# Attention heads as 32-row and 32-column strips of the matmul array in a four-layer graph network, steps reordered

### What is the reference?

```python
h = maximum(layernorm(x), 0); q, k = split(h @ W_qk.T); v = h @ W_v.T
x = x + softmax(sum((q @ k.T) / 8 * adj, -1), over nodes) * v
h = maximum(layernorm(x), 0); q, k, v = h @ Wq.T + bq, h @ Wk.T + bk, h @ Wv.T + bv     # 8 heads of 32
x = x + (softmax(q @ k.T * 32**-0.5 * (adj + adj)) @ v) @ Wo.T + bo                      # per head, then joined
h = maximum(layernorm(x), 0)
x = x + adj @ (h @ W + b) / sum(adj, -1)
h = maximum(layernorm(x), 0); Xw = h @ Wv + bv
e = leaky_relu(Xw @ aw[:d] (as a row) + Xw @ aw[d:] (as a column) + ab, 0.2)
t = adj * exp(e); t = t / sum(t, -1)
x = x + relu(h @ Wk[0] + (t @ h) @ Wk[1] + (t @ t @ h) @ Wk[2] + sum of bk)
```

### What was edited?

The stages for the heads are rewritten. q and k stay in SBUF as plain float32 columns (`q_cols`, `k_cols`), four heads to a tile of 128 partitions. The scores of a head are two float32 matmuls on the 32 partitions of that head, issued for four heads in turn, each head in its own bank. The exponential is taken ahead of the turn, with the negated maximum as bias and the row sum accumulated by ScalarE; GpSimd only negates the maximum. The turned tile is copied out of PSUM by ScalarE or VectorE, as a table (`OWNER`) says, and the context is computed turned, as 32 output rows per head from a 32-column weight and 256 moving columns. The reciprocals of the sums are widened, turned and multiplied in once per graph (`s_inv`, `s_wide`, `r_turn`, `r`, `c`). The DRAM detour, `c_rows` and `c_turn` are gone; `q1` and `k1` are single copies with a bias.

Other parts: all eight banks are one pool with a table of first banks; the low-part pass of each split product is a step of its own (`_ml`) that alone waits for the low part; ten of the sixteen normalizations go from VectorE to GpSimd; the adjacency's high and low parts have a buffer of their own and are made at the start; the leaky rectifier is ScalarE's identity with a bias, VectorE's maximum of e and 0.2 e, and one exponential; the stores go out by halves of a graph; loads and steps have a new order (`DUE`).

```diff
+OWNER = {
+    "adj_t": "SSVV", "adj_hi": "SSSS", "adj_lo": "VVGG", "split_hi": "SSSSSSSSS", "norm0": "GGVG",
+    "split_lo": "VGGGGVVGG", "qk0": "SSSS", "norm1": "GGVG", "q1": "SVSV", "k1": "VSSV", "v1": "SVVS",
+    "x1_bias": "GGGG", "pt": "SSSSVVSVSVSSSSSSVSVSVSVSSSVVSSVS", "s_wide": "GGVG", "r": "SSSS", "c_lo": "GVVV",
+    "x2_bias": "VVGV", "norm2": "GGVG", "norm3": "VVVG", "xw1": "SSSS", "alpha": "GGGG", "alpha_lo": "VGVV",
+    "xw0": "SSSS", "y1_lo": "VGGV", "xw0_bias": "VGVG",
+}
+
...
-            def stack(g, way, dst, parts):
-                for c, part in enumerate(parts):
-                    sp.dma_start(dst[c * HD:(c + 1) * HD, g % STACK_RING].bitcast(F32),
-                                 way[g, part].rearrange("(h e) n -> e h n", e=HD)).then_inc(s_stack[g % STACK_RING], 16)
...
-                if step == "centred":
-
-                    pool.wait_ge(s_masked, g * H + h + 1)
-                    slot = (g * H + h) % HEAD_RING
-                    for r in range(NT):
-                        at = slice(r * N, (r + 1) * N)
-                        last = nc.gpsimd.tensor_scalar(masked[:, slot, at], masked[:, slot, at], -1.0,
-                                                       s_top[:, slot, r:r + 1], ALU.mult, ALU.add)
-                    last.then_inc(s_centred, 1)
...
+                if step == "neg":
+                    pool.wait_ge(*done("masked", g, h))
+                    nc.gpsimd.tensor_scalar(s_neg[:, g, h], s_top[:, g, h], -1.0, 0.0, ALU.mult, ALU.add)\
+                        .then_inc(signal(step, g, h), 1)
...
+                    if step == f"norm{n}":
+                        pool.wait_ge(*done(f"rstd{n}", g))
+                        for r in range(NT):
+                            last = nc.gpsimd.tensor_scalar(x_norm(g)[:, r, :], x_in(n, g)[:, r, :], mean_neg[:, g, n, r:r + 1],
+                                                           rstd[:, g, n, r:r + 1], ALU.add, ALU.mult)
+                        last.then_inc(signal(step, g), 1)
...
-                if step == "probs":
-                    act.wait_ge(s_scores_t, g * H + h + 1)
-                    if g * H + h >= HEAD_RING:
-                        act.wait_ge(s_context, g * H + h + 1 - HEAD_RING)
-                    nc.scalar.activation(probs[:, (g * H + h) % HEAD_RING], bank_t[:, :], ACT.Exp, scale=-1.0)\
-                        .then_inc(s_probs, 1)
...
+                if step == "exp":
+                    act.wait_ge(*done("neg", g, h))
+                    for r in range(NT):
+                        at = slice(r * N, (r + 1) * N)
+                        last = nc.scalar.activation(row_slot(g, h)[:, at], row_slot(g, h)[:, at], ACT.Exp,
+                                                    bias=s_neg[:, g, h, r:r + 1], accum_out=s_sum[:, g, r, h:h + 1])
+                    last.then_inc(signal(step, g, h), 1)
+                if step == "pt":
+                    at = g * H + h
+                    act.wait_ge(*done("heads_turn", g, h))
+                    if at >= COL_RING:
+                        act.wait_ge(*done("context", (at - COL_RING) // H, (at - COL_RING) % H // STRIPS))
+                    if 5 <= at < 8:
+                        act.wait_ge(*done("split_lo", at + 1))
+                    if at < 3:
+                        act.wait_ge(*done("edge_dots", 0))
+                    nc.scalar.activation(col_slot(g, h), whole("heads_turn", g, h), ACT.Copy).then_inc(signal(step, g, h), 1)
...
-                if step == "edge_exp":
-
-                    act.wait_ge(s_e_ps, g + 1)
+                    act.wait_ge(*done("e_bias", g))
+                    nc.scalar.activation(left_hl[:, g, 0, :, 0:D], halves("xw2_mm", g, D), ACT.Copy)\
+                        .then_inc(signal(step, g), 1)
+                if step == "e_row":
+                    act.wait_ge(*done("edge_mm", g))
                     for r in range(NT):
-                        nc.scalar.activation(spare[:, g, 0, r], whole("xw2_mm", g)[:, 0:N], ACT.Exp, bias=e_bias[:, g, r, 0:1])
-                        last = nc.scalar.activation(spare[:, g, 1, r], whole("xw2_mm", g)[:, 0:N], ACT.Exp,
-                                                    bias=e_bias[:, g, r, 1:2], scale=0.2)
-                    last.then_inc(s_e, 1)
+                        last = nc.scalar.activation(spare[:, g, 1, r], whole("edge_mm", g)[:, 0:N], ACT.Identity,
+                                                    bias=e_bias[:, g, r, 0:1])
+                    last.then_inc(signal(step, g), 1)
+                if step == "e_exp":
+                    act.wait_ge(*done("e_max", g))
+                    nc.scalar.activation(spare[:, g, 1], spare[:, g, 1], ACT.Exp).then_inc(signal(step, g), 1)
                 if step == "xw1":
...
+                if step == "pt":
+                    at = g * H + h
+                    dve.wait_ge(*done("heads_turn", g, h))
+                    if at >= COL_RING:
+                        dve.wait_ge(*done("context", (at - COL_RING) // H, (at - COL_RING) % H // STRIPS))
+                    if 5 <= at < 8:
+                        dve.wait_ge(*done("split_lo", at + 1))
+                    if at < 3:
+                        dve.wait_ge(*done("edge_dots", 0))
...
+                if step == "s_inv":
+                    for all_done in all_of("exp", g, range(H)):
+                        dve.wait_ge(*all_done)
+                    nc.vector.reciprocal(s_inv[:, g], s_sum[:, g]).then_inc(signal(step, g), 1)
...
+                if step == "s_wide":
+                    dve.wait_ge(*done("s_inv", g))
+                    nc.vector.tensor_copy(rows[:, g].rearrange("p t (h e) -> p (t h) e", e=HD),
+                                          s_inv[:, g].rearrange("p t h -> p (t h)").unsqueeze(2).broadcast_to([P, NT * H, HD]))\
+                        .then_inc(signal(step, g), 1)
...
+                if step == "c":
+                    dve.wait_ge(*done("r", g))
+                    dve.wait_ge(*done("context", g, 1))
+                    nc.vector.tensor_tensor(spare[:, g, 1], halves("context", g, N), rows[:, g], ALU.mult)\
+                        .then_inc(signal(step, g), 1)
...
                 if step == "e_max":
-                    dve.wait_ge(s_e, g + 1)
-                    nc.vector.tensor_tensor(spare[:, g, 0], spare[:, g, 0], spare[:, g, 1], ALU.max).then_inc(s_e_max, 1)
+                    dve.wait_ge(*done("e_row", g))
+                    nc.vector.scalar_tensor_tensor(out=flat(spare[:, g, 1]), in0=flat(spare[:, g, 1]), scalar=0.2,
+                                                   in1=flat(spare[:, g, 1]), op0=ALU.mult, op1=ALU.max)\
+                        .then_inc(signal(step, g), 1)
...
+            LEFT_FIRST = (((0, 0), (0, 1)), ((1, 0),))
+            RIGHT_FIRST = (((0, 0), (1, 0)), ((0, 1),))
+
+            def passes(dst, lhs, rhs, which, first, wide, outputs=(0, 1)):
+                for r in outputs:
+                    todo = [(p, q, k) for p, q in which for k in range(KT)]
+                    for n, (p, q, k) in enumerate(todo):
+                        begins = first and n == 0 and (wide or r == 0)
+                        ends = not first and n == len(todo) - 1 and (wide or r == outputs[-1])
+                        last = nc.tensor.matmul(dst[:, r], lhs(p, k, r), rhs(q, k, r), start=begins, stop=ends)
                 return last
...
                 if step == "scores":
-                    at = g * H + h
-                    if at == 0:
-
-                        pe.wait_ge(s_edge_w, 1)
-                    if h == 0:
-                        pe.wait_ge(s_stack[g % STACK_RING], stacked(g))
-                    if at >= SCORE_BANKS:
-
-                        pe.wait_ge(s_masked, at + 1 - SCORE_BANKS)
+                    pe.wait_ge(*done("q1", g))
+                    pe.wait_ge(*done("k1", g))
                     for r in range(NT):
-                        last = nc.tensor.matmul(bank_s[at % SCORE_BANKS][:, r * N:(r + 1) * N], q_stack[0:DEEP, g % STACK_RING, ORDER[h], r * P:(r + 1) * P],
-                                                k_stack[0:DEEP, g % STACK_RING, ORDER[h], :], start=True, stop=True)
-                    last.then_inc(s_scores, 1)
-                if step == "scores_turn":
-                    at = g * H + h
-                    pe.wait_ge(s_centred, at + 1)
-                    if at > 0:
-                        pe.wait_ge(s_probs, at)
-                    turn(bank_t, lambda r, k: masked[:, at % HEAD_RING, r * N + k * P:r * N + (k + 1) * P]).then_inc(s_scores_t, 1)
+                        for i in range(STRIPS):
+                            at = slice(i * HD, (i + 1) * HD)
+                            last = nc.tensor.matmul(scores_ps(g, h * STRIPS + i)[:, r * N:(r + 1) * N],
+                                                    q_cols[at, g % 2, h, r * P:(r + 1) * P], k_cols[at, g % 2, h, :],
+                                                    start=True, stop=True)
```

(202 more changed lines are left out.)

828 lines of the change are left out of this document (373 added, 455 removed), and 66 rows, old and new, of tables (BANKS, DUE, FIRST_BANK, FREED_BY).

### What does the profiler show before the change?

The page is one execution under the profiler, slowest core; times in us unless marked ns, Lnnn a source line. Parts: engine busy times, 40 slices in busy tenths (PEclk is TensorE's granted clock), DMA queues, the critical chain, the costliest instruction groups (busy, mean ns, idle before and its releaser), DMA issues.

```text
span 214.6 us, 3404 instructions; the slowest of 8 cores (187.0 to 214.6 us)
## 1 busy us (share of the span) xinstructions
PE 180.5 (84%) x1168; PEld 174.4 (81%) x1168; DVE 124.8 (58%) x465; ACT 73.8 (34%) x143; POOL 89.5 (42%) x135
## 2 busy tenths in 40 slices
PE   0388095796949998999999999999999998799981
PEld 0267094595939987999999999999998997599980
DVE  2286319979945752351465224237588988763475
ACT  2262731335321741132212222122324236775520
POOL 1146652151503593331353332236431315185881
PEclk9999769589996988555575555557999999999997
DMA  4998960005796899700181000000000000000104
GB/s 129 261 246 153 241 96 0 0 3 195 153 262 180 253 184 289 157 0 0 46 210 40 3 2 0 0 0 0 3 0 0 3 2 0 3 0 3 49 2 147
DMA packets 18864, 17.78 MB, mean 83 GB/s; under 512 B 1696, under 2 KB 18720, under 8 KB 18848
## 3 DMA queue, kind: packets, MB, share of 16 engines
q1 hardware_dynamic: 18848, 17.57, 33.0%
HBM read 12.32 MB, written 5.24 MB: 82 GB/s over the span
## 4 chain that ended last, share of the span: by engine, by line
PE 53%; DVE 16%; DMA 13%; SPq 12%; issue 3%; ACT 1%; POOL 1%; DVEq 0%; POOLq 0%; ACTq 0%
PE work L778 20%; PE bank_c L865 15%; PE bank_t L772 9%; DMA k_stack<-k_way 8%; PE bank_s L846 6%; SPq L312 5%; DMA x_odd<-in_L_gnn_bk 4%; PE work L772 2%; SPq L335 2%; DVE stats L618 2%; DVE x_odd L585 2%; DMA q_way<-left_hl 2%; DVE spare L631 1%; DVE spare L585 1%; SPq L306 1%
## 5 line engine op out<-in xcount | busy, mean ns | idle before, releaser
L403 POOL TENSOR_SCALAR heads<-heads,s_top 128x256 f32<-128x256 f32 x64 | 30.2, 483 | 53.6 <-DVE s_top L691 53.5
L865 PEld LDWEIGHTS bank_c<-v_heads,heads 128*128 128x128 f32 x256 | 44.2, 261 | 0.0
L691 DVE CUSTOM_DVE_ANT_0 heads<-bank_s,adj_n 128x256 f32<-128x256 f32 x64 | 24.6, 422 | 32.5 <-PE bank_s L846 32.4
L865 PE MATMUL bank_c<-v_heads,heads 128*128 128x33 f32 x256 | 43.0, 326 | 0.0
L487 ACT ACTIVATE heads<-bank_t 128x512 f32<-128x512 f32 x32 | 19.1, 598 | 56.4 <-PE bank_t L772 56.3
L772 PE MATMUL bank_t<-ident,heads 128*128 128x128 f32 x128 | 28.3, 364 | 0.5 <-ACT heads L487 0.5
L778 PE MATMUL work<-w_v,xt_hl 128*128 128x384 f32 (+1 forms) x96 | 22.0, 399 | 5.8 <-DVE xt_hl L636 5.6
L778 PEld LDWEIGHTS work<-w_v,xt_hl 128*128 128x128 f32 x96 | 20.7, 263 | 6.4 <-DVE xt_hl L636 5.9
L846 PE MATMUL bank_s<-k_stack,q_stack 96*128 96x256 f32 x64 | 20.5, 414 | 4.1 <-DMA k_stack<-k_way 4.1
L772 PEld LDWEIGHTS bank_t<-ident,heads 128*128 128x128 f32 x128 | 21.7, 190 | 0.6 <-POOL heads L403 0.6
L778 PE MATMUL work<-left_hl,right_hl 128*128 128x256 f32 (+1 forms) x144 | 18.8, 285 | 1.2 <-DVE left_hl L721 0.7
(11 more groups left out here) (115 smaller groups left out, 282.9 us busy)
## 6 DMA issues: line engine op xcount, KB each, us to landing
q_stack<-q_way SPq DMA_DIRECT2D x12, 256.0 KB, 5.4
k_stack<-k_way SPq DMA_DIRECT2D x12, 256.0 KB, 7.4
k_way<-right_hl SPq DMA_DIRECT2D x4, 512.0 KB, 3.4
q_way<-left_hl SPq DMA_DIRECT2D x4, 512.0 KB, 8.7
x_even<-in_x SPq DMA_DIRECT2D x4, 256.0 KB, 6.9
adj_n<-in_adj SPq DMA_DIRECT2D x4, 256.0 KB, 6.7
out_x<-x_even SPq DMA_DIRECT2D x4, 256.0 KB, 2.2
spare<-in_L_gnn_Wk SPq DMA_DIRECT2D x2, 256.0 KB, 9.2
```

The lines of the kernel that those rows point to most:

```text
L403: last = nc.gpsimd.tensor_scalar(masked[:, slot, at], masked[:, slot, at], -1.0, s_top[:, slot, r:r + 1], ALU.mult, ALU.add)
L691: last = nc.vector.tensor_tensor_reduce(masked[:, slot, r * N:(r + 1) * N], bank_s[at % SCORE_BANKS][:, r * N:(r + 1) * N], adj_n[:, g, r, :],
L865: last = nc.tensor.matmul(ctx_ps[:, r, h % HG, :], probs[:, at % HEAD_RING, k * N + r * P:k * N + (r + 1) * P], v_heads[:, g, k, ORDER[h], ...
```

### How long did it take before?

| what | value |
|---|---|
| time, median of 3 runs | 201.78 us (201.08 to 202.4) |
| profiled execution, slowest core (core 1) | span 214.6 us, mean granted TensorE clock 0.811 |
| the other cores of it | 187.0 us (core 6, clock 0.942) to 198.4 us (core 4, clock 0.893) |
| busy on core 1: TensorE matmul, VectorE, ScalarE, GpSimd | 180.5, 124.8, 73.8, 89.5 us |
| chain that ended last on core 1 | TensorE 53%, VectorE 16%, DMA 13%, SyncE's queue 12% |

### What did the forecast say?

TensorE bounds the kernel before, VectorE then takes over. Core 6's 187 us, less 30 of TensorE work, plus 8 given back, less 10 for the detour, gives about 155; 11 for the slowest core makes 166 us, range 155 to 180.

### What happened to the run time?

The edit saved 25.0% of the run time.

| kernel | time, median | profiled execution, spans of the cores | granted clock of the cores |
|---|---|---|---|
| before | 202.09 us (201.08 to 203.72, 4 runs) | 187.0 to 214.6 us | 0.811 to 0.942 |
| after | 149.99 us (148.96 to 151.16, 4 runs) | 145.6 to 148.0 us | 0.992 to 1.000 |

The medians lie 52.1 us apart (before has one run more here than ahead of the change), and the ratio is 0.750, with a 95% interval of 0.740 to 0.760.

What follows compares the result with a forecast made beforehand.

Steps and rivals of the forecast that it cites:

- TensorE's sum: Heads' context and scores: 128 strip matmuls take 18 us instead of 47.6, so TensorE loses about 30, standing near 125 us.
- the price used: Context and scores: 0.14 us per 65-column float32 product, four times the columns giving at most 0.56 us each.
- VectorE and ScalarE: Whole kernel, core 6: VectorE's 124.7 us taken as unchanged, ScalarE's 73.6 us become about 100.
- VectorE then takes over: After TensorE's loss of about 30 us, VectorE, taken as unchanged at 124.7 us, becomes the limiting engine.
- the 8 us given back to its waits: Heads' stage: of TensorE's 30 us saved, 8 are lost again to VectorE and its waits.
- 10 for the detour: DRAM detour of q and k: its removal and what follows it take 10 us off core 6.
- With TensorE less on the path I keep 11 of them: Slowest core of a timed run: of some 15 us above core 6, 11 stay, giving 166 us.
- The way to the other side: Context and scores: strips do not overlap, 24 us more on TensorE less 10 for the detour, about 216 us; slower 0.04.
- The rival's 72 us: Context and scores without strip overlap: 128 x 0.56 = 72 us of matmuls against 47.6; chance of slower 0.04.

### Why was the prediction wrong: right about the work taken off, wrong about what would be given back?

**The main cause.** The time fell from 202.09 to 149.99 us because the heads' matmuls run in four strips of the array at once. With the strips taken away from scores and context, at the same count, type and moving columns and with every matmul on all 128 rows, the new kernel took 184.36 us: the strips are worth 34.4 of the 52.1 us. The other 17.7 us (14 by the ratio of 0.929 to the kernel before) are the rest of the change, and they come net of a cost, since context and scores issued one after another take 29.0 + 29.0 us on one core where the old forms took 47.6. A large part of the rest seems to be the DRAM detour: with the scores' wait for it taken from the old kernel alone the time fell by 9 us by the ratio of 0.953 and by 12.3 us by the medians, and a lighter detour put into the new kernel cost 15.6. These overlap with the clock and are not added up.

**TensorE's sum: right, by luck in one step.** Predicted was that 128 float32 matmuls in four strips would take 18 us instead of 47.6 and leave TensorE near 125 us. Measured were 17.8 and 127.2 us. But the price used, 0.14 us for 65 columns, was that of half a matmul, since float32 matmuls leave two records each: 16 matmuls, not 32, took the 4.5 us. (The old context likewise was four matmuls of 33 columns per head, 128 in all and not eight per head, at 31.7 / 128 = 0.25 us each.) And time does not go four times up with four times the columns: 256 columns took 29.0 / 64 = 0.45 us alone, 65 columns 4.5 / 16 = 0.28. Nor is the gain of four strips four: 29.0 against 8.6 us for the context is 3.4, 29.0 against 9.2 for the scores 3.2. Three errors cancelled. The Trainium skill, on the page "TensorE: Matmul & The Clock Gate", section "Measured speedup vs the span model", gives 3.07 times for four row tiles with 512 columns, and the 3.2 of this kernel with 256 agrees within 5%.

**VectorE and ScalarE: the amounts right, the role wrong.** Predicted were 124.7 us unchanged and about 100 us; measured were 123.9 and 92.2 on core 6. The failed step is "VectorE then takes over", with the 8 us given back to its waits. TensorE stayed the engine that bounds: between 52 and 120 us it was busy 67.2 of 68 us, with VectorE at 60.1 beside it. With all normalizations on VectorE, 5.8 us more work there, the kernel took 1.7 us more; with the strips taken from the context alone, 20.4 us more work on TensorE, it took 17.1 us more. Two engines with almost equal sums did not block each other here; how much of that is owed to the pool of eight banks, the deeper rings or the new order was not tried. Core 6 came to 147.0 us instead of 155, which is half of the 16 us by which the prediction was off. Its TensorE lost 12.6 us of idle time, where the sum had a net 2 (10 for the detour less the 8): 6.6 of them in the first 52 us, for which the sum had no term of its own, 3.8 between 52 and 120 us and 2.3 behind. Which part of the change gave the 6.6 was not tried.

**The detour: about right for the wait, open for the whole.** 10 us were taken off. The old kernel with the scores' wait taken away was 9 to 12 us faster. Its writes of q and k to DRAM were still there, and on one core TensorE still stood 2.7 us behind ScalarE, which had waited 1.7 us for such a write, so the whole detour may have cost more. In the new kernel with a detour put back each graph's round trip of about 6 us stood on the chain, and TensorE waited 13.2 us for it.

**The slowest core: the other failed step.** "With TensorE less on the path I keep 11 of them" took the 15 us between the best and the slowest core as something that mostly stays. It went down to about 3 us (149.99 against core 6's 147.0), and these 8 us are the other half of the 16. The distance went with the granted clock: in the profiled execution the best core took 187.0 us at 0.942 and the slowest 214.6 at 0.811, and of these 27.6 us 25.9 are TensorE's busy time (180.5 beside 154.6). Before, the clock fell to the 1.2 GHz level behind the waits for the stacks, and on the slowest core it stayed near it from 88 to 145 us. Afterwards all eight cores of the profiled execution hold 0.992 to 1.000, and the lowest core of any execution has 0.973.

That a wait can start a fall is shown: with a detour put into the new kernel the mean clocks fell to 0.939 to 0.968, and on the core looked at the clock fell behind the first round trip and the fourth, though not behind the two between. The Trainium skill says on the same page, section "HAM oscillation — how this bites in real kernels", that a wait for DMA between bursts lets the clock fall, and the trace agrees for that first round trip, behind which the clock stood at 0.50. What kept the old kernel at the low level for 57 us with TensorE fully busy was not isolated. Its context of 33 moving columns per matmul does not do it alone: with the same context and the scores' wait for the stacks taken away, no fall in the same stage lasted over some 12 us, and no core's mean clock in four executions was under 0.922.

**The way to the other side.** The rival was that strips do not overlap, at 216 us. Its case was built: without overlap and with the scores still on 32 rows each the kernel took 203.87 us, no faster than the 202 of before. So the risk was real, but it takes two things: 45 us more of matmul than with the strips, on the slowest core's page, and a clock that then falls. With the scores on all 128 rows the clock stayed up, and the kernel took 184.36 us, less than before. The rival's 72 us for these matmuls were too many: they took 58.0 us at the full clock.

### What carries over to other kernels?

Heads of 32 fit the array four at a time: issue four matmuls in turn on four different 32-row or 32-column strips, each to its own bank or partitions, and price them as one alone over 3.2 to 3.4. Before a price is taken from a row of the trace, divide by matmuls in the code, not by records. And when a core's clock is the reason that it is the slowest, ask whether the change removes what lets the clock fall: here the distance of the slowest core to the best shrank by some 12 us, beside 30 us of matmul time taken off.

### What did the runs show of the hardware?

- The granted clock can fall while TensorE is busy nearly all the time. With single score matmuls on 32 rows it fell to 0.5 on core 0 (TensorE busy 4.92 of 5 and 4.77 of 5 us in the stretches before); every core of every execution of that kernel had a mean of 0.957 or less, and it cost the slowest core 19.5 us. With the same matmuls on 128 rows, equally busy, it stayed at 1.00. Four 32-row matmuls at once also keep it up (0.992 to 1.000 in the profiled execution).
- Once low, it can stay low under a busy TensorE for very different times: 57 us on one core of the kernel before, with a brief rise to 0.80 at 108 us, 24 us on another, 3 to 14 us in the same stage on the rest. Why is open.
- A float32 matmul of 256 moving columns costs 0.45 us alone at full clock (29.0 us for 64, in scores and context alike). On 32 rows it is hardly dearer: 30.5 us for 64 on core 6, stretches at the lower clock included.
- ScalarE's row sum is not free: each of the 64 exponentials is followed by a read of the accumulator of 197 ns, 12.6 us in all. VectorE's after the maximum takes 82 ns.
